# A decoder layer's ternary weights: the low halves of a row tile move from ScalarE to one product of GpSimd

## The chip, the cores and the metric

The kernel runs on one core of one Trainium2 chip. The metric is the device time of one execution in microseconds (us), as the median of several runs; lower is better. The engines are named as in the profile: PE (TensorE), ACT (ScalarE), DVE (VectorE), POOL (GpSimd), and SP (SyncE), whose queue issues all DMAs here.

## The reference

The layer is causal self-attention with ternary ("bitlinear") weights, causal cross-attention without weights, and a mixture of low-rank experts. Only the first part matters for the change:

```python
def _ternary_dequant(w):                       # w is 1024 x 1024, groups of 128 columns
    wg = w.reshape(O, g, GROUP_SIZE)
    scale = jnp.clip(jnp.mean(jnp.abs(wg), axis=-1, keepdims=True), EPS)
    wn = wg / scale
    q = jnp.where(wn > THRESHOLD, 1.0, jnp.where(wn < -THRESHOLD, -1.0, 0.0))
    return (q * scale).reshape(O, I)
q = split_heads(_bitlinear(x, w_q)); k = ...(x, w_k); v = ...(x, w_v)   # x: 16 x 256 x 1024
...
return _bitlinear(y, w_o)
```

Each of w_q, w_k, w_v and w_o is replaced by signs (-1, 0, 1) times one scale per row and group of 128 columns, and then used as the weight of a projection.

## The kernel before

The kernel has two halves, `self_attention` and `second_half`. The change lies in the first, and there in its beginning. Every float32 operand of a matrix product is split into two float16 halves, high and low (the rest), and the product is the sum of three products of halves. A weight is therefore kept as 15 blocks of 128 columns: eight high ones and seven low ones (a row's scales are first divided by a factor that makes the scale of group 0 exact in float16, so that group has no low half). `NWH` is 15.

The four weights are made ternary on the chip in 32 tiles of 128 rows, numbered n = 0 to 31 in the order of the table `made`. Tile n passes these stations:

- SP loads 128x1024 float32 into a stage (`load_weights`, L505).
- DVE (`ternary`, L949) sums magnitudes by group (L958, `asum`), works out bounds and scales in small instructions (L965 to L979, among them `bounds` and `scaleR`), multiplies the weights by an inverse bound into an integer `count` (L982), and clips it to the sign as float16 (L989, `sign`).
- POOL (`halves_of_scales`, L882) splits the eight scales of a row into `high` (L885) and `low` (L889).
- ACT (`scaled_rows`, L763) writes the tile's rows: 8 activations sign x scaleR, rounded to float16, and 7 activations sign x low, each 128x128, into `rows`.
- SP transposes the 15 blocks with one DMA into the weight (`transpose_weights`, L519); for w_o it takes two DMAs, the high blocks and the low blocks (L523).

`sign` and `rows` have two slots for the first 24 tiles (q, k, v) and one slot for the last 8 (w_o). So DVE writes sign n only when ACT has used sign n-2 (n-1 for w_o), and ACT writes rows n only when the DMA has read rows n-2 (n-1). The semaphore `halved` counts both halves of every tile.

Tiles 0 to 7 come first (the prologue). Then a hand-written pipeline runs in steps g, one pair of heads of one batch entry per step, 128 in the first half. Each engine walks the steps with a list of its own. Steps 0 to 3 hold three tiles each, steps 4 to 7 two, steps 8 to 11 one; later steps hold none. The tiles stand at fixed places k = 0, 1, 2 of a step's list (`tiles_at`). What matters of one step:

- PE: projections of q and k for step g (L71), scores of step g-1 (L87, L91), weighted sums of step g-2 (L118), and a piece of the value or output projection.
- ACT: `high_y` (L808), `projection` of step g from PSUM into `raw` (L818), tile k=0, high halves of values (L799), exponentials and high halves of the probabilities of g-1 (L108, L829), tile k=1, sometimes `high_tile` (L792), tile k=2.
- DVE: tile k=0, `rotated` (L1062 to L1074: the rotary embedding of g-1, five instructions that end in `qk`, for which PE waits), values by their factors (L1021), tile k=1, `maxima` of g-1 (L101), low halves of values (L1028), `normalised` of g-2 (L1078, L1082), tile k=2.
- POOL: scales of tile k=0, `low_y` (L899), scales of tile k=1, `low_probabilities` of g-1 (L905), sometimes `low_tile` (L894), scales of tile k=2.
- SP: loads and stores of x, `transpose_y` (L567), `swap` (L578: copies `raw` with its quarters exchanged for the rotation), and the weights' loads and transposes.

Every engine runs its list in order, so whoever waits holds up what stands behind it.

Of the kernel before, what the change touches and what calls it, by code (L numbers as in the profile page):

```python
# [13 lines left out]
ALU = mybir.AluOpType  # L14
# [3 lines left out]
P = 128  # L18
# [4 lines left out]
DT = D // P  # L23
# [142 lines left out]
def self_attention(nc, consts, banks, mats, rope_cos, rope_sin, x, scratch, queries,  # L166
# [192 lines left out]
    with st:  # L359
        def sem(name):  # L360
            return st.enter_context(nc.semaphore(name))
# [14 lines left out]
        counted = sem("counted")  # L376
        inverse_done = sem("inverse_done")
        signs = sem("signs")
        halved = sem("halved")
        wT_in = [sem(f"wT_in{p}") for p in range(2)]  # L380
        woT_in = [sem(f"woT_in{i}") for i in range(2)]
        a_loaded = [sem(f"a_loaded{k}") for k in range(ERT)]
# [96 lines left out]
        def _(sp):  # L479
# [28 lines left out]
            def transpose_weights(n):  # L508
                m, t = tiles[n]
                if n == NQKV:  # L510
                    for k in (1, 2):
                        sp.wait_ge(*weights_transposed(NQKV - k))
                after = n + NS if n < NQKV else n + (1 if n == 4 * DT - 2 else 2)
                if n < NQKV - NS or NQKV <= n < 4 * DT - 1 and n != 4 * DT - 3:
                    load_weights(after)
                to, rows = wT[m][:, :, bass.ts(t, P)], staged(n)[3]
                if n < NQKV:
                    sp.wait_ge(halved, 2 * n + 2)
                    sp.dma_start_transpose(to, rows).then_inc(weights_transposed(n)[0], 16)  # L519
                else:  # L520
                    for i, (first, end) in enumerate(((0, DT), (DT, NWH))):
                        sp.wait_ge(halved, 2 * n + i + 1)
                        sp.dma_start_transpose(to[:, first:end], rows[:, first * P:end * P]) \  # L523
                            .then_inc(half_transposed(n, i)[0], 16)

# [22 lines left out]

            def load_sum(m):
                if m == 0:  # L550
                    sp.wait_ge(halved, 2 * 4 * DT)
                sp.wait_ge(x_lo, split[before(("q", m))] + 1)
                sp.dma_start(tile(("q", m)), x_t[m]).then_inc(sum_loaded(m)[0], 16)

# [207 lines left out]
        def _(act):  # L762
            def scaled_rows(n):  # L763
                sign, rows = staged(n)[2:]
                act.wait_ge(signs, n + 1)
                act.wait_ge(low_done, n + 1)
                if 1 < n < NQKV:
                    act.wait_ge(*weights_transposed(n - 2))
                for i, scale in ((0, scaleR), (1, low)):
                    if n > NQKV:  # L770
                        act.wait_ge(*half_transposed(n - 1, i))
                    for g in range(i, NG):
                        last = act.activation(rows[:, bass.ts(half_tile(i, g), P)],
                                              sign[:, bass.ts(g, GROUP)], ACT.Copy,
                                              scale=scale[:, n % NS, g:g + 1])
                    last.then_inc(halved, 1)

            def high_ahead(c):
                act.wait_ge(j_ready, ready(("w", 0, c)))
# [93 lines left out]
        def _(pool):  # L873
# [8 lines left out]
            def halves_of_scales(n):  # L882
# [6 lines left out]
                pool.tensor_tensor(low[:, u, :], scaleR[:, u, :], high[:, u, :],  # L889
                                   ALU.subtract).then_inc(low_done, 1)  # L890

            def low_tile(c):
                pool.wait_ge(x_hi, split[c] + 1)
                pool.tensor_tensor(xh[:, 1], tile(c), xh[:, 0], ALU.subtract).then_inc(x_lo, 1)  # L894
# [21 lines left out]
            for n in range(len(made[-1])):  # L916
                if n < NT:
                    reciprocal_root(norms[n])
                halves_of_scales(n)
                if n == 2 * NT + 1:  # L920
                    pool.wait_ge(tables_in, 32)
                    for table in (cos, sin):
                        pool.tensor_scalar(table[:], table[:], 1.0 / W_SCALE, None, ALU.mult) \
                            .then_inc(tables_done, 1)
                if n < NT:
                    low_tile(norms[n])
                if n == 2 * NT:
                    reciprocal_root(norms[NT])
            for g in range(GEND):
                for n in tiles_at(g, 0):  # L930
                    halves_of_scales(n)
                if 0 <= g - SUMS - 1 < GP:
                    low_y(g - SUMS - 1)
                if g in stats_at:
                    reciprocal_root(stats_at[g])
                for n in tiles_at(g, 1):
                    halves_of_scales(n)
                if 0 <= g - SCORES < GP:
                    low_probabilities(g - SCORES)
                if g in split_at:  # L940
                    low_tile(split_at[g])
                for n in tiles_at(g, 2):
                    halves_of_scales(n)
                for n in range(NT) if g == GP + 1 else ():
                    low_first_values(n)

        @block.vector
        def _(dve):
            def ternary(n):  # L949
# [11 lines left out]
                if n == 0:  # L961
                    dve.wait_ge(zeroed, 5)
                if n >= NS:
                    dve.wait_ge(halved, 2 * (n - NS) + 2)
                dve.scalar_tensor_tensor(  # L965
                    bounds[:, u, 0:2], asum[:, u, :].unsqueeze(1).broadcast_to([P, 2, NG]),
                    SCALE_EPS * GROUP, parts.unsqueeze(2).broadcast_to([P, 2, NG]),
# [16 lines left out]
                                  .broadcast_to([P, NG, GROUP]), ALU.mult).then_inc(counted, 1)  # L984
                before = n - 2 if n < NQKV else n - 1
                if before >= 0 and n != NQKV:
                    dve.wait_ge(halved, 2 * before + 2)
                dve.wait_ge(counted, n + 1)
                dve.tensor_scalar(sign, count, -1.0, 1.0, ALU.max, ALU.min).then_inc(signs, 1)  # L989

# [823 lines left out]
```

## Time and profile before

| | us |
|---|---|
| median of 3 runs | 2278.14 (2277.64 to 2280.89) |
| the profiled execution, its own time | 2285.66 |
| its span, first to last instruction | 2283.4 |
| busy: PE, DVE, ACT, POOL | 2063.9, 1642.1, 1172.9, 975.8 |

The profiled execution lies 7.5 us above the median. In the span's 40 slices of 57 us, PE is busy 1, 6, 5, 7 and 8 tenths in the first five, and 9 tenths in almost every slice from there to the middle of the span; ACT is busy 6, 9, 7 and 6 tenths in the first four and 3 to 4 from there to the middle. The tiles of the change are all made in the first 250 us.

### The profile page before, as it was taken

What the parts mean: (1) busy time and instruction counts of PE and PEld (TensorE: products, weight loads), DVE (VectorE), ACT (ScalarE), POOL (GpSimd) and SP (SyncE); (2) the same over time, 40 slices, a digit from 0 to 9 for tenths busy, and PEclk for the clock granted to TensorE, in tenths of its full rate; (3) what the DMA queues carried; (4) which work ended last, traced back from release to release, by engine and by line L of the source; (5) the groups of instructions that cost most, each with busy time, mean ns of one, the idle gap of its engine ahead of it and who ended that gap; (6) DMA issues with size and microseconds to landing.
All of it is one profiled execution on the core that took longest, in us unless ns stands there. A gap on an engine that the chain in (4) does not pass through costs nothing. (4 is left out here: it accounts for less than half of the span.)

```text
span 2283.4 us, 52017 instructions
## 1 busy us (share of the span) xinstructions
PE 2063.9 (90%) x19320; PEld 1329.2 (58%) x19320; DVE 1642.1 (72%) x4595; ACT 1172.9 (51%) x3114; POOL 975.8 (43%) x919
## 2 busy tenths in 40 slices
PE   1657899999999999999999999997789899988978
PEld 1435566666666666666666666665345555554544
DVE  7877678777777777787777777766566667676664
ACT  6976434333433333333334334334677767686761
POOL 4333334334433333343343333433565656565651
PEclk9878999999999999999999999998899999999999
DMA  9977665665657666556556566568999999999862
GB/s 240 196 157 150 133 145 132 145 143 134 151 123 160 140 139 137 144 131 157 140 135 152 124 160 134 123 160 213 223 203 221 204 230 211 223 215 216 186 131 73
DMA packets 800572, 372.82 MB, mean 163 GB/s; under 512 B 746553, under 2 KB 746809, under 8 KB 800321
## 3 DMA queue, kind: packets, MB, share of 16 engines
q1 hardware_dynamic: 800320, 369.50, 71.1%
q8 instruction: 154, 2.52, 0.5%
q14 instruction: 98, 0.79, 0.1%
HBM read 104.11 MB, written 49.28 MB: 67 GB/s over the span
## 5 line engine op out<-in xcount | busy, mean ns | idle before, releaser
L108 ACT ACTIVATE prob<-prob,negmax 128x128 f32<-128x128 f32 (+1 forms) x1024 | 428.5, 444 | 175.0 <-DVE negmax L101 173.7
L905 POOL TENSOR_TENSOR halves<-prob,halves 128x384 f16<-128x384 f32 x256 | 239.7, 937 | 583.8 <-ACT halves L829 583.8
L71 PE MATMUL ps_j<-xT,wT 128*128 128x256 f16 x3634 | 416.6, 275 | 24.6 <-DMA wT<-rows_qkv 24.6
L101 DVE CUSTOM_DVE_ANT_0 prob<-ps_s,mask 128x128 f32<-128x128 f32 (+1 forms) x1024 | 304.3, 353 | 170.2 <-PE ps_s L91 170.0
L71 PEld LDWEIGHTS ps_j<-xT,wT 128*128 128x128 f16 x3634 | 359.0, 99 | 85.3 <-issue 24.8
L1062 DVE TENSOR_TENSOR raw<-raw,cos 128x512 f32<-128x512 f32 x128 | 140.4, 1097 | 249.7 <-DMA swp<-raw 249.7
L818 ACT ACTIVATE raw<-ps_j,factor_qk 128x256 f32<-128x256 f32 x158 | 66.2, 470 | 451.0 <-PE ps_j L71 451.0
L1582 POOL TENSOR_TENSOR halves<-prob,halves 128x768 f16<-128x768 f32 x128 | 210.7, 1646 | 174.1 <-ACT halves L1532 174.1
L71 PE MATMUL ps_t<-xT,wT 128*128 128x256 f16 x2254 | 255.5, 273 | 0.0
L71 PEld LDWEIGHTS ps_t<-xT,wT 128*128 128x128 f16 x2254 | 221.3, 98 | 36.4
L71 PE MATMUL ps_j<-wT,yT 128*128 128x512 f16 x897 | 205.4, 385 | 0.0
L71 PE MATMUL ps_j<-wT,xT 128*128 128x512 f16 x874 | 196.4, 381 | 0.0
L818 ACT ACTIVATE raw<-ps_t,factor_qk 128x256 f32<-128x256 f32 x98 | 41.1, 471 | 288.4 <-PE ps_t L71 288.4
L1064 DVE TENSOR_TENSOR swp<-swp,sin 128x512 f32<-128x512 f32 x128 | 172.4, 1347 | 0.0
L876 POOL TENSOR_TENSOR small<-small 128x1 f32<-128x1 f32 x62 | 34.4, 554 | 312.8 <-DVE small L1007 312.8
L71 PE MATMUL ps_t<-wT,xT 128*128 128x512 f16 x598 | 139.6, 391 | 7.6 <-DMA wT<-rows_qkv 7.6
L71 PEld LDWEIGHTS ps_j<-wT,yT 128*128 128x128 f16 x897 | 85.4, 99 | 98.2 <-issue 4.9
L899 POOL TENSOR_TENSOR yh<-y,yh 128x256 f16<-128x256 f32 x128 | 130.7, 1021 | 22.6 <-ACT yh L808 22.6
L71 PEld LDWEIGHTS ps_j<-wT,xT 128*128 128x128 f16 x874 | 83.4, 98 | 95.4 <-issue 2.1
L829 ACT ACTIVATE halves<-prob 128x384 f16<-128x384 f32 x256 | 133.8, 523 | 8.1
L71 PE MATMUL ps_t<-wT,yT 128*128 128x512 f16 x575 | 129.5, 381 | 0.0
L1532 ACT ACTIVATE halves<-prob 128x768 f16<-128x768 f32 x128 | 108.0, 843 | 37.4 <-DMA probT<-halves 34.0
(194 smaller groups left out, 3594.1 us busy)
## 6 DMA issues: line engine op xcount, KB each, us to landing
swp<-raw SPq DMA_DIRECT2D x512, 64.0 KB, 2.0
xin<-in_x SPq DMA_DIRECT2D x33, 512.0 KB, 4.4
kv_ahead<-in_ctx SPq DMA_DIRECT2D x16, 1024.0 KB, 6.3
x_kept<-after_self_attention SPq DMA_DIRECT2D x16, 1024.0 KB, 5.8
xres<-in_x SPq DMA_DIRECT2D x31, 512.0 KB, 4.3
after_self_attention<-xres SPq DMA_DIRECT2D x30, 512.0 KB, 3.3
queries<-q2T SPq DMA_DIRECT2D x30, 512.0 KB, 3.1
out<-x SPq DMA_DIRECT2D x10, 1024.0 KB, 5.0
```

Source lines behind the costliest of these rows:

```text
L71: last = pe.matmul(out, lhs(t[0], a), rhs(t[1], a), start=a == 0 and t is terms[0], stop=a == n_tiles - 1 and t == (0, 0))
L101: dve.tensor_tensor_reduce(scores[:, cols], bank[:, cols], hidden, scale, NO_SCORE, ALU.add, ALU.min, least[:, n:n + 1]).then_inc(done, 1)
L108: last = act.activation(prob[:, cols], prob[:, cols], ACT.Exp, scale=-1.0, bias=least[:, n:n + 1], accum_out=None if sums is None else sum ...
L818: last = act.activation(raw[:, g % 2, w], bank(("qk", g, 0))[:, bass.ts(w, T)], ACT.Copy, scale=factor_qk[:, w, t:t + 1])
L829: act.activation(halves[:, e, 0, :], prob[:, e], ACT.Copy) \
L876: pool.tensor_tensor(rstd[:], rstd[:], minus_half[:], ALU.pow).then_inc(ln_pow, 1)
L899: pool.tensor_tensor(yh[:, :, 1, pair], y[:, g % 2], yh[:, :, 0, pair], ALU.subtract).then_inc(y_lo, 1)
L905: pool.tensor_tensor(halves[:, e, 1, :], prob[:, e], halves[:, e, 0, :], ALU.subtract).then_inc(prob_lo, 1)
L1062: dve.tensor_tensor(z, z, cos[:].unsqueeze(1).broadcast_to([P, 2, T]), ALU.mult) \
L1064: dve.tensor_tensor(swp[:], swp[:], sin[:].unsqueeze(1).broadcast_to([P, 2, T]), ALU.mult).then_inc(sin_done, 1)
L1532: act.activation(halves[:, g % 2, :, 0, :], prob[:, g % 2], ACT.Copy) \
L1582: pool.tensor_tensor(halves[:, g % 2, :, 1, :], prob[:, g % 2], halves[:, g % 2, :, 0, :], ALU.subtract).then_inc(prob_lo, 1)
```

## The change

ACT writes only the eight high blocks of a tile. The seven low blocks are written by POOL in one instruction of 128x896 elements, the signs (float16) times `low`, which is repeated 128 times along a group. `halved` becomes two semaphores, one for each half, and whoever waited for a tile waits for both; for w_o each DMA waits for its own half. ACT no longer waits for the split of the scales; POOL now waits for the signs and for the DMA that read the rows slot. On POOL the product of a tile stands right behind the split of its scales.

```diff
-        halved = sem("halved")
+        halved = [sem(f"halved{i}") for i in range(2)]
...
                 if n < NQKV:
-                    sp.wait_ge(halved, 2 * n + 2)
+                    for i in range(2):
+                        sp.wait_ge(halved[i], n + 1)
                     sp.dma_start_transpose(to, rows).then_inc(weights_transposed(n)[0], 16)
                 else:
                     for i, (first, end) in enumerate(((0, DT), (DT, NWH))):
-                        sp.wait_ge(halved, 2 * n + i + 1)
+                        sp.wait_ge(halved[i], n + 1)
...
             def scaled_rows(n):
                 sign, rows = staged(n)[2:]
                 act.wait_ge(signs, n + 1)
-                act.wait_ge(low_done, n + 1)
                 if 1 < n < NQKV:
                     act.wait_ge(*weights_transposed(n - 2))
-                for i, scale in ((0, scaleR), (1, low)):
-                    if n > NQKV:
-                        act.wait_ge(*half_transposed(n - 1, i))
-                    for g in range(i, NG):
-                        last = act.activation(rows[:, bass.ts(half_tile(i, g), P)],
-                                              sign[:, bass.ts(g, GROUP)], ACT.Copy,
-                                              scale=scale[:, n % NS, g:g + 1])
-                    last.then_inc(halved, 1)
+                if n > NQKV:
+                    act.wait_ge(*half_transposed(n - 1, 0))
+                for g in range(NG):
+                    last = act.activation(rows[:, bass.ts(g, P)], sign[:, bass.ts(g, GROUP)],
+                                          ACT.Copy, scale=scaleR[:, n % NS, g:g + 1])
+                last.then_inc(halved[0], 1)
...
+            def low_rows(n):
+                sign, rows = staged(n)[2:]
+                pool.wait_ge(signs, n + 1)
+                pool.wait_ge(low_done, n + 1)
+                if 1 < n < NQKV:
+                    pool.wait_ge(*weights_transposed(n - 2))
+                if n > NQKV:
+                    pool.wait_ge(*half_transposed(n - 1, 1))
+                pool.tensor_tensor(
+                    rows[:, NG * P:].rearrange("p (g i) -> p g i", g=NG - 1),
+                    sign[:, GROUP:].rearrange("p (g i) -> p g i", g=NG - 1),
+                    low[:, n % NS, 1:].unsqueeze(2).broadcast_to([P, NG - 1, GROUP]),
+                    ALU.mult).then_inc(halved[1], 1)
...
                 halves_of_scales(n)
+                low_rows(n)
...
                 for n in tiles_at(g, 0):
                     halves_of_scales(n)
+                for n in tiles_at(g, 0):
+                    low_rows(n)
                 if 0 <= g - SUMS - 1 < GP:
                     low_y(g - SUMS - 1)
```

(The same call of `low_rows` follows the tiles k=1 and k=2; DVE's two waits on `halved` and SP's one in `load_sum` become waits on both semaphores.)

On POOL, step 1 of the pipeline before (tiles 11 and 12, the probabilities of step 0, tile 13; L885 and L889 split a tile's scales, L905 makes low halves of probabilities):

```order
L885 TENSOR_TENSOR high<-bounds,ratio 128x8
L889 TENSOR_TENSOR low<-scaleR,high 128x8
L885 TENSOR_TENSOR high<-bounds,ratio 128x8
L889 TENSOR_TENSOR low<-scaleR,high 128x8
L905 TENSOR_TENSOR halves<-prob,halves 128x384 x2
L885 TENSOR_TENSOR high<-bounds,ratio 128x8
L889 TENSOR_TENSOR low<-scaleR,high 128x8
```

And the same step of the changed kernel, where L900 is the new product and L919 is the old L905:

```order
L885 TENSOR_TENSOR high<-bounds,ratio 128x8
L889 TENSOR_TENSOR low<-scaleR,high 128x8
L900 TENSOR_TENSOR rows_qkv<-sign_qkv,low 128x896
L885 TENSOR_TENSOR high<-bounds,ratio 128x8
L889 TENSOR_TENSOR low<-scaleR,high 128x8
L900 TENSOR_TENSOR rows_qkv<-sign_qkv,low 128x896
L919 TENSOR_TENSOR halves<-prob,halves 128x384 x2
L885 TENSOR_TENSOR high<-bounds,ratio 128x8
L889 TENSOR_TENSOR low<-scaleR,high 128x8
L900 TENSOR_TENSOR rows_qkv<-sign_qkv,low 128x896
```

A product of 896 elements now stands behind every split, and two of them stand ahead of the low probabilities of a step with three tiles.

On POOL, steps 10 and 11 before (tiles 30 and 31 of w_o, `low_y` on L899, `low_tile` on L894):

```order
L885 TENSOR_TENSOR high<-bounds,ratio 128x8
L889 TENSOR_TENSOR low<-scaleR,high 128x8
L899 TENSOR_TENSOR yh<-y,yh 128x2x128
L905 TENSOR_TENSOR halves<-prob,halves 128x384 x2
L894 TENSOR_TENSOR xh<-xin,xh 128x1024
L885 TENSOR_TENSOR high<-bounds,ratio 128x8
L889 TENSOR_TENSOR low<-scaleR,high 128x8
L899 TENSOR_TENSOR yh<-y,yh 128x2x128
```

And in the changed kernel (L913 is the old L899, L908 the old L894):

```order
L885 TENSOR_TENSOR high<-bounds,ratio 128x8
L889 TENSOR_TENSOR low<-scaleR,high 128x8
L900 TENSOR_TENSOR rows_o<-sign_o,low 128x896
L913 TENSOR_TENSOR yh<-y,yh 128x2x128
L919 TENSOR_TENSOR halves<-prob,halves 128x384 x2
L908 TENSOR_TENSOR xh<-xin,xh 128x1024
L885 TENSOR_TENSOR high<-bounds,ratio 128x8
L889 TENSOR_TENSOR low<-scaleR,high 128x8
L900 TENSOR_TENSOR rows_o<-sign_o,low 128x896
L913 TENSOR_TENSOR yh<-y,yh 128x2x128
```

The product of tile 30 now stands ahead of the `low_y` of step 7, the last of batch entry 0.

On ACT, the end of step 5 and the start of step 6 before (the last high halves of probabilities, tile 23, `high_tile` on L792, `high_y`):

```order
L829 ACTIVATE halves<-prob 128x384
L773 ACTIVATE rows_qkv<-sign_qkv,scaleR 128x128 x8
L773 ACTIVATE rows_qkv<-sign_qkv,low 128x128 x7
L792 ACTIVATE xh<-xin 128x1024
L808 ACTIVATE yh<-y 128x2x128
```

And in the changed kernel:

```order
L829 ACTIVATE halves<-prob 128x384
L774 ACTIVATE rows_qkv<-sign_qkv,scaleR 128x128 x8
L792 ACTIVATE xh<-xin 128x1024
L808 ACTIVATE yh<-y 128x2x128
L818 ACTIVATE raw<-ps_j,factor_qk 128x256 x2
```

Seven activations less stand between the probabilities and `high_tile`, as in every tile.

## Rows read from the trace of the kernel before

**Rows 1.** Busy time by stretch (us): PE, PEld, DVE, ACT, POOL, then PEclk, DMA share, GB/s

```profile
0.00:67.60 67.60, 18.80 (x123) 13.72 (x123) 50.84 (x115) 48.71 (x156) 26.59 (x44) 1.00 0.91 230
67.60:138.80 71.20, 34.92 (x273) 24.42 (x274) 63.39 (x155) 61.91 (x198) 23.00 (x30) 0.72 0.98 202
...
262.00:400.00 138.00, 137.58 (x1227) 92.66 (x1226) 106.93 (x250) 54.77 (x125) 52.21 (x48) 1.00 0.57 131
```

**Rows 2.** Groups of ACT in the first 300 us: busy us, mean ns, idle before

```profile
L773 ACT ACTIVATE rows_qkv<-sign_qkv,scaleR 128x128 f16<-128x128 f16 x192 | 58.5, 388 | 14.8 <-DMA wT<-rows_qkv 10.7 <-POOL low L889 4.0
L773 ACT ACTIVATE rows_qkv<-sign_qkv,low 128x128 f16<-128x128 f16 x168 | 51.3, 388 | 0.0
```

**Rows 3.** DVE's waits, 0 to 67.6 us: total us, times, longest us

```profile
DVE sign_qkv L989 <- ACT rows_qkv L773: 7.0, 5, 3.7
```

**Rows 4.** DVE's waits, 67.6 to 138.8 us

```profile
DVE v L1028 <- ACT v L799: 1.7, 1, 1.7
DVE sign_qkv L989 <- ACT rows_qkv L773: 1.7, 3, 0.7
```

**Rows 5.** DVE's waits, 138.8 to 179.3 us

```profile
DVE v L1028 <- ACT v L799: 3.9, 1, 3.9
DVE asum L958 <- DMA stage_o<-in_L_attn_w_o: 3.6, 1, 3.6
DVE sign_o L989 <- ACT rows_o L773: 2.8, 1, 2.8
DVE ps_t L1021 <- ACT factor_v L838: 1.8, 1, 1.8
```

**Rows 6.** DVE's waits, 179.3 to 262 us

```profile
DVE asum L958 <- DMA stage_o<-in_L_attn_w_o: 10.6, 2, 7.0
DVE sign_o L989 <- ACT rows_o L773: 3.7, 2, 2.2
DVE v L1028 <- ACT v L799: 2.2, 1, 2.2
```

**Rows 7.** Timeline of POOL: start us, us, instruction, idle before

```profile
102.70 2.13 POOL L894 TENSOR_TENSOR xh<-xin,xh 128x1024 f16<-128x1024 f32 x1 [4.41 <-ACT xh L792]
...
132.83 0.67 POOL L899 TENSOR_TENSOR yh<-y,yh 128x256 f16<-128x256 f32 x1 [9.56 <-ACT yh L808]
```

**Rows 8.** Timeline of all engines: a product of POOL beside DVE's work, twice

```profile
11.67 2.12 POOL L894 TENSOR_TENSOR xh<-xin,xh 128x1024 f16<-128x1024 f32 x1 [1.83 <-ACT xh L792]
...
12.05 1.21 DVE L958 TENSOR_REDUCE asum<-stage_qkv 128x8 f32<-128x1024 f32 x1
13.29 0.53 DVE L965 SCALAR_TENSOR_TENSOR bounds<-asum,small 128x16 f32<-128x16 f32 x1
...
139.49 0.69 DVE L1062 TENSOR_TENSOR raw<-raw,cos 128x512 f32<-128x512 f32 x1 [0.70 <-DMA swp<-raw]
...
139.65 2.62 POOL L905 TENSOR_TENSOR halves<-prob,halves 128x384 f16<-128x384 f32 x2 [5.17 <-ACT halves L829]
...
140.10 1.40 DVE L1064 TENSOR_TENSOR swp<-swp,sin 128x512 f32<-128x512 f32 x1
```

**Rows 9.** The page's costliest groups: busy us, mean ns, idle before

```profile
L101 DVE CUSTOM_DVE_ANT_0 prob<-ps_s,mask 128x128 f32<-128x128 f32 (+1 forms) x1024 | 304.3, 353 | 170.2 <-PE ps_s L91 170.0
```

**Rows 10.** Timeline of ACT and SP in steps 5 and 6

```profile
163.03 1.04 ACT L792 ACTIVATE xh<-xin 128x1024 f16<-128x1024 f32 x1
...
173.51 0.52 SPq L505 DMA_DIRECT2D stage_o<-in_L_attn_w_o  x1
```

**Rows 11.** Timeline of POOL, SP and PE in steps 10 and 11

```profile
226.85 1.11 POOL L899 TENSOR_TENSOR yh<-y,yh 128x256 f16<-128x256 f32 x1
...
227.99 3.87 SPq L567 DMA_TRANSPOSE yT<-yh  x2
...
234.44 1.91 SPq L505 DMA_DIRECT2D stage_o<-in_L_attn_w_o  x1
...
247.49 0.34 PE L87 MATMUL ps_s<-qk 64*128 64x128 f16 x6 [4.04 <-DVE qk L1074]
```

More of the change, by code:

```diff
@@ L550, in load_sum @@
                 if m == 0:
-                    sp.wait_ge(halved, 2 * 4 * DT)
+                    for i in range(2):
+                        sp.wait_ge(halved[i], 4 * DT)
                 sp.wait_ge(x_lo, split[before(("q", m))] + 1)
@@ L937, in _ @@
                     halves_of_scales(n)
+                    low_rows(n)
                 if 0 <= g - SCORES < GP:
@@ L943, in _ @@
                     halves_of_scales(n)
+                    low_rows(n)
                 for n in range(NT) if g == GP + 1 else ():
@@ L963, in ternary @@
                 if n >= NS:
-                    dve.wait_ge(halved, 2 * (n - NS) + 2)
+                    for i in range(2):
+                        dve.wait_ge(halved[i], n - NS + 1)
                 dve.scalar_tensor_tensor(
@@ L986, in ternary @@
                 if before >= 0 and n != NQKV:
-                    dve.wait_ge(halved, 2 * before + 2)
+                    for i in range(2):
+                        dve.wait_ge(halved[i], before + 1)
                 dve.wait_ge(counted, n + 1)
```

## The prediction, made before the changed kernel was run

> **What bounds the kernel now.** First the busy time by stretch [rows 1]. From 262 us on PE is busy 137.6 of 138.0 us, so nothing this change touches can bound anything there. Before that PE is busy 18.8 of 67.6 us (prologue and step 0) and 34.9 of 71.2 (steps 1 to 4). A gain or loss is therefore a shift of the moment from which PE runs without gaps, about 247 us, where it waits 4.0 us for `qk` of DVE [rows 11], and everything behind moves by as much. In steps 1 to 4 DVE is busy 63.4 of 71.2 us, ACT 61.9, and the DMA share is 0.98 [rows 1]: three resources close to full at once, of which the change relieves one and loads another. Second, DVE's waits, because PE waits for DVE, in the same stretches [rows 3 to 6]. They show how much of DVE's time ACT holds: 7.0 us, then 3.4, then 8.5, then 5.9, some 25 us in all.
>
> **What ACT saves.** The low group is 168 + 56 activations; the 168 of the first 24 tiles are busy 51.3 us [rows 2], 0.305 us each since they overlap, so seven cost 2.1 us and eight 2.4. Every tile's rows are done 2.1 us sooner on ACT, if POOL is done by then. A wait of DVE on ACT can give back 2.1 us at most. The 4.0 us in which ACT waited for the split of the scales [rows 2] also go; they lay in one wait of ACT, beside which DVE worked, and I cost them at nothing.
>
> **What the product costs on POOL.** No row shows 128x896. POOL's products of two operands take 0.67 us for 256 elements and 2.13 for 1024 [rows 7], that is 1.90 ns an element and 0.18 us to start, so 896 take 1.89 us. Bounds: without the start 1.70 us; at the 2.62 ns an element of the short one 2.35 us. That an operand is repeated has no row, and I take 1.89. The Trainium skill, "GPSIMD Engine Reference", section "4.1 Engine selection", advises against this change: elementwise products of two tensors belong on VectorE, since GpSimd is about twice as slow. The 4497 ns for 2048 elements in section "3.1 Elementwise — side-by-side cycle accounting" make 1.97 us as an estimate for 896; by that figure each collision below would cost 0.08 us more and the forecast would move by under a microsecond. No row here has DVE do the same product.
>
> **What it costs DVE.** A product of POOL and some of DVE's instructions exclude each other. While POOL ran 2.12 us from 11.67, DVE's sum of magnitudes took its usual 1.21 us, but `bounds`, begun at 13.29, ended at 13.82, just after POOL's end at 13.79 [rows 8]. Later two products of POOL of 384 elements, 0.91 us each at the rate above, took 2.62 together beside the rotation, and L1064 took 1.40 us where L1062 just before took 0.69 [rows 8]: the two engines took turns, instruction by instruction. `maxima`, which reads PSUM and one tile of SBUF, means 353 ns over all its 1024 instructions of 128 and 256 elements [rows 9], which leaves no room for being held; I take it as free. So a product of 1.89 us delays DVE wherever DVE has the sum of `bounds`, `count`, `sign` or the rotation to do, and not beside the sum of magnitudes, `maxima` or work on PSUM.
>
> The product of tile n can start when sign n is written, and then DVE goes on with what its list has next. Three cases:
> - Next is another tile: the sum of magnitudes covers 1.24 us (12.05 to 13.29 [rows 8]); product and start end some 2.0 us after the sign. DVE loses 0.75 us.
> - Next is the rotation (tile k=0 of every step): its first instruction slips in, and the product then holds the other four. DVE loses 1.9 us.
> - Next is `maxima` (tile k=1): it covers the product, and DVE loses nothing.
>
> **The sum, as DVE's lateness at four points.**
> 1. At 67.6 us: tiles 2 to 10 are of the first kind, 9 x 0.75 = 6.8 us lost. ACT's waits of 7.0 us [rows 3] are given back where the sign itself is later. Net 0. (PE's first projection starts some 3 us sooner, since the transposes do; PE then waits longer for `qk`.)
> 2. At 138.8: four rotations, 7.6, and three changes from k=2 to k=0, 2.3; given back 1.7 + 1.7 [rows 4]. Net +6.5 us.
> 3. At 179.3: two more rotations, 3.8, so 10.3. But DVE idles here 3.9 + 3.6 + 2.8 + 1.8 = 12.1 us [rows 5], all of it on chains that do not begin with DVE. The last of them is the load of tile 26, issued at 173.51 because SP first had to transpose the x tile made at 163.03 behind tile 23 on ACT [rows 10]. That chain gets 2.1 us shorter by the seven activations and about as much longer because the probabilities ahead of them wait for a later `maxima`. Net 0: the lateness is absorbed, and tile 26 arrives when it did.
> 4. From there to 247: with one slot for w_o the product of tile n waits for the DMA of tile n-1, so in steps 7 and 8 it starts after the rotation. The sign that waited 2.2 us on ACT [rows 6] gives back 2.1. By step 9 the transpose is in time, and its rotation loses 1.9. In step 10 the rotation's loss falls into the 7.0 us that DVE waits for the load of tile 31 [rows 6]. That load, however, comes later: it stands behind the transposes of y on SP (227.99, then 234.44), which wait for the `low_y` that ended at 227.96 [rows 11]. The order on POOL now puts the product of tile 30 ahead of that `low_y`: 1.9 us and one instruction of DVE in between, 0.7, so +2.6. In step 11 the rotation loses 1.9 again.
>
> Together 0 + 0 - 2.1 + 1.9 + 2.6 + 1.9 = +4.3 us, rounded to +4.5. The profiled execution took 2285.7 us; the changed one would take 2290.2. The median of the runs lies 7.5 us lower, so I predict **2282.6 us**. A tile's three waits on two semaphores instead of one I cost at nothing: DVE and SP wait there anyway for the later half; with no such wait to hide it, a passed wait would be under the 0.1 us by which the starts of neighbouring instructions differ.
>
> **The rivals.**
> *ScalarE was the bound (faster).* If the products mostly fall beside the sum of magnitudes, `maxima` and DVE's own waits, DVE keeps what ACT gives back: with each wait capped at 2.1 us, 5.4 [rows 3], 3.4 [rows 4], 6.0 [rows 5] (its sign and the load behind it are one chain) and 5.7 [rows 6], 20.5 in all. About half would meet the DMAs, whose share was 0.91 and 0.98 [rows 1]: -12 us, **2266**. For it: ACT's 61.9 of 71.2 us. Against it: the rotation stands directly behind a sign in eleven steps. It decides if a product misses the rotation in more than half of the steps.
>
> *The lateness is not absorbed (much slower).* If a product takes 2.35 us, points 1 and 2 lose 0.46 more in each of 16 collisions, 7.4, so DVE comes to step 5 with 13.9 us. From 8.3 on (12.1 - 3.8) the idle time of steps 5 and 6 does not hold it: 5.6 us remain, and with point 4 at 5.5 the sum is +11; where the load of tile 26 is held up by late probabilities too, +14. I put it at +12, **2290**.
>
> *Nothing to be seen.* Points 1 to 3 cancel as above, and the two late collisions of point 4 fall into waits: **2278**. For it: 10.6 us of waits for the stage loads in that stretch [rows 6]. Against it: the last rotation, in step 11, has no wait behind it.
>
> **How the numbers follow.** A measurement of this kernel can tell about 0.2%, 4.6 us, from no change. The forecast (+2 to +9) gets 0.42, and as its value sits at that bound I split it, 0.22 slower and 0.20 the same. ScalarE as the bound gets 0.23, lateness that is not absorbed 0.22, nothing to be seen 0.13. That makes 0.23 faster, 0.33 the same, 0.44 slower. The range goes to -10 us, which takes in the upper half of the faster case, and to +17, which takes in nearly all of the slowest: 2268 to 2295.
>
> **What would show it.** In the changed profile: (a) POOL's 128x896 at 1.9 us where DVE leaves it alone, 32 times, and longer in the mean; (b) no low group on ACT, and ACT busy about 68 us less; (c) DVE's waits on ACT mostly gone before 138.8 us, but L1064 and L965 longer, and DVE not earlier at the rotations of steps 1 to 4, rather 4 to 8 us later; (d) the load of tile 26 and DVE's wait for it at about the same time; (e) the transposes of y 2 to 3 us later; (f) PE's last wait for `qk` near 252 us instead of 247. The step is wrong if DVE reaches the rotations of steps 1 to 4 earlier than before: then ACT held the pipeline and the exclusion cost little. It is also wrong if the shift at 247 us differs from the change in the total.

## The result, and the profile after

The changed kernel takes 2286.33 us as the median of 11 runs (2284.03 to 2291.1), the kernel before beside it 2278.14 (11 runs). The two medians are 8.2 us apart; the ratio over all these runs is 1.0029, with a 95% interval of 1.0019 to 1.004: slower by about 6.6 us. The profiled execution took 2288.66 us, 2.3 above its median; its span is 2286.5. Busy time moved as the change says: ACT 1172.9 to 1109.0 us, POOL 975.8 to 1038.4, and DVE, whose work did not change, 1642.1 to 1667.8.

Busy time by stretch of the changed kernel, with the columns of [rows 1]:

```profile
0.00:67.60 67.60, 19.70 (x123) 14.14 (x123) 59.87 (x116) 30.34 (x92) 45.59 (x53) 1.00 0.90 237
67.60:138.80 71.20, 38.75 (x292) 26.28 (x293) 66.47 (x147) 39.58 (x118) 46.52 (x45) 0.74 0.91 203
138.80:179.30 40.50, 27.44 (x202) 16.87 (x200) 36.01 (x75) 23.09 (x66) 22.41 (x21) 0.79 0.61 121
179.30:262.00 82.70, 55.77 (x458) 38.44 (x456) 62.13 (x134) 35.14 (x97) 38.68 (x37) 0.81 0.70 146
```

Against [rows 1], ACT (fourth busy column) is busy 39.6 instead of 61.9 us in steps 1 to 4, and DVE (third) is busy 3 to 9 us more in each of the two stretches up to 138.8, with 116 and 147 instructions instead of 115 and 155: time in which it is held.

The new groups of POOL and of ACT in the first 300 us (busy us, mean ns, idle before):

```profile
L900 POOL TENSOR_TENSOR rows_qkv<-sign_qkv,low 128x896 f16<-128x896 f16 x24 | 44.0, 1834 | 16.1 <-DMA wT<-rows_qkv 9.6 <-DVE sign_qkv L1010 4.2
...
L900 POOL TENSOR_TENSOR rows_o<-sign_o,low 128x896 f16<-128x896 f16 x8 | 15.1, 1893 | 24.9 <-DMA wT<-rows_o 24.3
```

```profile
L774 ACT ACTIVATE rows_qkv<-sign_qkv,scaleR 128x128 f16<-128x128 f16 x192 | 58.4, 388 | 30.5 <-DMA wT<-rows_qkv 19.0 <-DVE sign_qkv L1010 11.5
```

For w_o POOL stands idle 24.3 us ahead of its eight products, until a DMA has read the rows of the tile before. And the low group of ACT [rows 2] is gone; what is left of ACT waits for DMAs and for DVE.

DVE's waits from 179.3 to 262 us, which answer to [rows 6]:

```profile
DVE asum L977 <- DMA stage_o<-in_L_attn_w_o: 8.4, 2, 7.5
DVE v L1049 <- ACT v L799: 4.8, 1, 4.8
DVE sign_o L1010 <- POOL rows_o L900: 3.3, 2, 1.6
```

The wait for ACT's `v`, 2.2 us before, is now 4.8, although ACT has half as much to do; and where the sign waited for ACT it waits for POOL. PE's last wait for `qk` ends 5.0 us later than in [rows 11], near the 252 us that were forecast:

```profile
252.53 0.50 PE L87 MATMUL ps_s<-qk 64*128 64x128 f16 x6 [5.97 <-DVE qk L1095]
```

**Two collisions.** Timeline of DVE and POOL at the end of step 2 and the start of step 3 (start us, us, instruction):

```profile
103.22 1.21 DVE L977 TENSOR_REDUCE asum<-stage_qkv 128x8 f32<-128x1024 f32 x1
...
103.78 1.68 POOL L900 TENSOR_TENSOR rows_qkv<-sign_qkv,low 128x896 f16<-128x896 f16 x1
104.46 1.02 DVE L985 SCALAR_TENSOR_TENSOR bounds<-asum,small 128x16 f32<-128x16 f32 x1
...
107.82 0.69 DVE L1083 TENSOR_TENSOR raw<-raw,cos 128x512 f32<-128x512 f32 x1
...
108.09 1.95 POOL L900 TENSOR_TENSOR rows_qkv<-sign_qkv,low 128x896 f16<-128x896 f16 x1
108.43 2.16 DVE L1085 TENSOR_TENSOR swp<-swp,sin 128x512 f32<-128x512 f32 x1
110.01 1.11 POOL L913 TENSOR_TENSOR yh<-y,yh 128x256 f16<-128x256 f32 x1
110.63 1.04 DVE L1089 TENSOR_TENSOR raw<-raw,swp 128x512 f32<-128x512 f32 x1
```

The sum of magnitudes keeps its 1.21 us beside a product, and `bounds` behind it (0.17 alone) ends at 105.48, just after the product. The product at 108.09 costs the rotation 1.48 us in L1085 (0.68 alone) and, with `low_y` behind it, 0.35 in L1089. Forecast were 0.75 and 1.9; the trace has 0.85 and 1.83. The Trainium skill, "SBUF — State Buffer", section "Who interferes with whom", says the same: a reduction never meets GpSimd, an instruction of DVE with two operands in SBUF does, and the one that comes second is blocked for the whole of the other. These rows agree with it (1.21 us beside a product, and 2.16 behind one).

**The queue.** Timeline of step 7 (tiles 26 and 27), all engines:

```profile
194.66 0.52 ACT L829 ACTIVATE halves<-prob 128x384 f16<-128x384 f32 x1
...
196.64 2.40 POOL L900 TENSOR_TENSOR rows_o<-sign_o,low 128x896 f16<-128x896 f16 x1 [3.79 <-DMA wT<-rows_o]
199.01 1.96 POOL L919 TENSOR_TENSOR halves<-prob,halves 128x384 f16<-128x384 f32 x2
...
200.99 1.40 SPq L590 DMA_TRANSPOSE probT<-halves  x1
203.06 3.92 SPq L525 DMA_TRANSPOSE wT<-rows_o  x2
...
208.30 2.44 ACT L774 ACTIVATE rows_o<-sign_o,scaleR 128x128 f16<-128x128 f16 x8 [9.03 <-DMA wT<-rows_o]
...
211.26 0.69 DVE L1049 TENSOR_TENSOR v<-ps_j,v 128x512 f16<-128x512 f32 x1 [4.80 <-ACT v L799]
```

ACT has both high halves of the probabilities done at 195.2 us. POOL makes their low halves (L919) only from 199.0, for the product of tile 27 stands ahead, and that waits until 196.6 for the DMA that reads the rows of tile 26. So SP issues the probabilities' transpose at 200.99, and behind it, in order, that of tile 27; so ACT starts the rows of tile 28 at 208.30 and `v` behind them; and for `v` DVE waits. In the kernel before POOL began 0.1 us after ACT had made the first high half:

```profile
196.09 0.52 ACT L829 ACTIVATE halves<-prob 128x384 f16<-128x384 f32 x1
...
196.69 0.92 POOL L905 TENSOR_TENSOR halves<-prob,halves 128x384 f16<-128x384 f32 x1 [1.96 <-ACT halves L829]
...
198.88 1.40 SPq L587 DMA_TRANSPOSE probT<-halves  x1
```

### The profile page after: what moved, and what is told of

Its sections match the earlier page's. It is cut to its first block and busy times, and to the rows that moved or that the text cites. A ratio compares the mean times of both kernels' runs of the same rounds, so it can differ in the third digit from the quotient of the medians.

```text
span 2286.5 us, 51878 instructions
## 1 busy us (share of the span) xinstructions
PE 2064.0 (90%) x19320; PEld 1329.4 (58%) x19320; DVE 1667.8 (73%) x4595; ACT 1109.0 (49%) x2890; POOL 1038.4 (45%) x951
## 5 line engine op out<-in xcount | busy, mean ns | idle before, releaser
L919 POOL TENSOR_TENSOR halves<-prob,halves 128x384 f16<-128x384 f32 x256 | 238.7, 933 | 546.1 <-ACT halves L829 545.6
L101 DVE CUSTOM_DVE_ANT_0 prob<-ps_s,mask 128x128 f32<-128x128 f32 (+1 forms) x1024 | 304.3, 353 | 169.9 <-PE ps_s L91 169.5
L1083 DVE TENSOR_TENSOR raw<-raw,cos 128x512 f32<-128x512 f32 x128 | 134.1, 1048 | 247.6 <-DMA swp<-raw 247.6
L1085 DVE TENSOR_TENSOR swp<-swp,sin 128x512 f32<-128x512 f32 x128 | 186.8, 1459 | 0.0
L913 POOL TENSOR_TENSOR yh<-y,yh 128x256 f16<-128x256 f32 x128 | 131.3, 1026 | 2.9 <-ACT yh L808 2.9
```

Of the source, the lines that this page charges most:

```text
L101: dve.tensor_tensor_reduce(scores[:, cols], bank[:, cols], hidden, scale, NO_SCORE, ALU.add, ALU.min, least[:, n:n + 1]).then_inc(done, 1)
L913: pool.tensor_tensor(yh[:, :, 1, pair], y[:, g % 2], yh[:, :, 0, pair], ALU.subtract).then_inc(y_lo, 1)
L919: pool.tensor_tensor(halves[:, e, 1, :], prob[:, e], halves[:, e, 0, :], ALU.subtract).then_inc(prob_lo, 1)
L1083: dve.tensor_tensor(z, z, cos[:].unsqueeze(1).broadcast_to([P, 2, T]), ALU.mult) \
L1085: dve.tensor_tensor(swp[:], swp[:], sin[:].unsqueeze(1).broadcast_to([P, 2, T]), ALU.mult).then_inc(sin_done, 1)
```

## The experiments

Theory A, formed on this trace: the loss is made in steps 6 to 11, by the queue on POOL. Theory B: it is made in all steps, by the holding of DVE. Five marks of each profiled execution, in us, and the times; "before, again" is the kernel before in a second profiled execution. A step's rotation is that of its heads, which DVE makes within the next step's list. The mark that counts is the last: when DVE has `qk` of step 10 done, for which PE waits last.

| kernel | sums of tile 8 | rotation of step 4 | sums of tile 24 | sums of tile 26 | qk of step 10 | median | ratio to before (95%) |
|---|---|---|---|---|---|---|---|
| before | 46.4 | 139.5 | 157.5 | 179.2 | 247.4 | 2278.14 | |
| before, again | 45.0 | 138.2 | 156.4 | 178.1 | 245.0 | 2274.89 (one run) | |
| the change | 48.5 | 142.5 | 154.8 | 173.5 | 252.5 | 2286.33 | 1.0029 (1.0019 to 1.004) |
| 1 q, k, v on POOL | 48.8 | 143.3 | 155.7 | 173.7 | 242.9 | 2276.33 | 0.9986 (0.9975 to 0.9997) |
| 2 w_o on POOL | 45.1 | 136.4 | 152.7 | 173.5 | 251.9 | 2288.55 | 1.0039 (1.0024 to 1.0053) |
| 3 nearly no product | 44.9 | 134.0 | 146.6 | 164.8 | 235.9 | 2270.32 | 0.9962 (0.9948 to 0.9975) |
| 4 idle product | 52.3 | 147.7 | 159.9 | 178.6 | 249.5 | 2284.62 | 1.0028 (1.0017 to 1.0038) |
| 5 wait moved | 45.0 | 136.4 | 152.3 | 173.1 | 241.5 | 2278.13 | 0.9995 (0.9985 to 1.0004) |
| 6 products behind | 49.2 | 143.0 | 155.4 | 174.6 | 244.5 | 2279.09 | 0.9996 (0.9986 to 1.0005) |
| 7 first tiles on ACT | 48.7 | 139.2 | 150.2 | 168.1 | 238.2 | 2272.55 | 0.9966 (0.9952 to 0.998) |
| 8 and the prologue | 45.9 | 141.0 | 152.0 | 169.9 | 239.7 | 2273.88 | 0.9977 (0.9968 to 0.9986) |
| 9 second tiles alone | 46.9 | 140.2 | 154.1 | 172.2 | 241.4 | 2276.19 | 0.9988 (0.9977 to 0.9999) |
| 10 after the rotation | 48.7 | 139.1 | 150.6 | 168.9 | 238.1 | 2271.21 | 0.995 (0.9931 to 0.9968) |
| 7, timed again | 49.2 | 139.7 | 150.7 | 168.8 | 238.2 | 2270.91 | 0.9954 (0.9937 to 0.9972) |

The two profiles of the kernel before differ by 1.1 to 1.5 us from tile 8 on and by 2.5 at the last mark; smaller differences of marks are read as nothing. Time after the last mark differs too: own time less mark is 2030 to 2038 us in these executions. The medians of several runs less the marks are 2031 to 2037 us, while the marks go from 235.9 to 252.5: so most of what parts these kernels is made ahead of the last mark.

### 1 and 2: which tiles lose

The change with the low halves of one part of the tiles back on ACT (1: w_o's, n >= NQKV; 2: those of q, k and v):

```diff
     # scaled_rows, ACT
                 last.then_inc(halved[0], 1)
+                if n >= NQKV:            # in 2: n < NQKV
+                    act.wait_ge(low_done, n + 1)
...
+                    for g in range(1, NG):
+                        last = act.activation(rows[:, bass.ts(half_tile(1, g), P)], ...,
+                                              scale=low[:, n % NS, g:g + 1])
+                    last.then_inc(halved[1], 1)
     # low_rows, POOL
+                if n >= NQKV:            # in 2: n < NQKV
+                    return
```

> GpSimd makes the low halves of the first 24 tiles alone; those of w_o's eight stay on ScalarE. Theory A (the loss is made in steps 6 to 11, where the product of a w_o tile waits on GpSimd for a transpose to land and the probabilities queue behind it): up to the load of tile 26 all as in the changed kernel (its sum of magnitudes near 173.5 us, 5.7 earlier than before), the later loss of 10.7 us mostly gone, PE's last wait for qk ends 1 to 5 us earlier than in the kernel before (251.5), ratio to the kernel before 0.998 to 1.000. Theory B (the products of all tiles cost by holding VectorE in the rotations): the loss is spread over all steps, PE's last wait ends 2 to 4 us later than before, ratio 1.001 to 1.002.

> The reverse: GpSimd makes the low halves of w_o's eight tiles alone, those of the first 24 stay on ScalarE. Theory A: tile 26 comes as before (sum of magnitudes near 179), and then the same 10.7 us are lost, some of it hidden in the waits for the stage loads: PE's last wait for qk ends 6 to 11 us later than before, ratio 1.003 to 1.005. Theory B: 1 to 3 us later, ratio 1.000 to 1.0015.

Both ratios came out as theory A had them. The two parts add up: 0.9986 and 1.0039 are -3.2 and +8.9 us of 2280, together +5.7, where the change has +6.6. The whole loss is w_o's, and theory B falls as an account of the total. Run 2's marks are not all as expected. Tile 26 came at 173.5 us, not near 179 as expected, with all of q, k and v on ACT: something else in the change brings it forward (run 5). And the last mark is 4.5 us later than in the first profile of before (6.9 against the second), where 6 to 11 were expected. The small gain of run 1 is not shown to be the product's: run 5 has no product at all on POOL and reaches the last mark no later than run 1 (241.5 and 242.9), and the intervals of the two ratios overlap.

### 3 and 4: what the relief is worth, and what the exclusion costs

The product's price without ACT's relief, as an idle product beside the kernel before, has no result: its tiles need 1792 bytes of each partition of SBUF, the memory that the engines work in, and 96 were left. Runs 3 and 4 come at it from the other side.

Run 3 cuts the product to one element of a group (it leaves out nearly all low halves). Run 4 has the same cut, and adds for the first 24 tiles a product of full size whose result nobody uses:

```diff
     # low_rows, POOL
+                size = GROUP if n in (0, 1, NQKV) else 1
                 pool.tensor_tensor(rows[...][:, :, :size], sign[...][:, :, :size], ...)
+                if n < NQKV:             # in 4 only
+                    pool.tensor_tensor(last_set[3][:, :D - P]..., last_set[3][:, D - P:2 * (D - P)]...,
+                                       ones..., ALU.mult).then_inc(idle, 1)
```

> The changed kernel with GpSimd's product cut to the first element of each group, but for tiles 0, 1 and 24 (so nearly all low halves are left out): what ScalarE's relief gives when GpSimd takes no time. If ScalarE's time held the pipeline up: PE's last wait for qk ends 10 to 20 us earlier than before, ratio 0.991 to 0.996. Rival (DMAs and VectorE hold it up as well, share 0.91 to 0.98): 2 to 6 us earlier, ratio 0.997 to 0.999.

> The kernel with nearly no product (which left out nearly all low halves), and beside it, for the first 24 tiles, a product of the full size whose result nobody waits for, on tiles that nobody else uses. It takes GpSimd's time and excludes VectorE, and delays no row. Between the kernel with nearly no product and the changed one, the sum of magnitudes of tile 24 moved from 146.6 to 154.8 us and sign 13 from 78.0 to 80.5. If exclusion makes this: tile 24 near 153 to 155, the rotations of steps 1 to 4 later than with nearly no product by 1 to 9 us, growing. Rival (what costs is that the low half of the rows is ready later): tile 24 near 147 to 149.

Run 3: the relief of ACT alone (with the moved wait of run 5 in it) is worth 9 to 11.5 us at the last mark against the two profiles of before, at the lower end of what the first theory said, and 0.9962 in time, between the two. Against run 5, which has the moved wait alone (241.5), it is worth 5.6 us. So ACT did hold the pipeline up. From 235.9 to 252.5 us the product gives back 16.6: 7.0 with the first 24 tiles (242.9 in run 1, where ACT makes w_o's low halves again), the rest with w_o.

Run 4: a product whose result nobody uses is enough, and no late row is needed. The run does not part the holding of DVE from the time that the product takes in POOL's list. From tile 8 to tile 24 the kernel takes 107.7 us, where it takes 101.7 with nearly no product and 106.3 in the change. (Tile 24 itself came at 159.9, later than the 153 to 155 expected. Tile 8 is late already, 3.8 us behind the change: in the prologue tiles 0 and 1 have both products, and every later tile a short one besides.)

### 5: the wait that the change drops in passing

```diff
     # scaled_rows of the kernel before
-                act.wait_ge(low_done, n + 1)
...
                 for i, scale in ((0, scaleR), (1, low)):
+                    if i:
+                        act.wait_ge(low_done, n + 1)
```

> The kernel before; only ScalarE's wait for the split of the scales moves from ahead of the high group to ahead of the low group, as the change does in passing. In the run with w_o alone on GpSimd, tile 26 came at 173.5 instead of 179.2 although ScalarE made all halves of the first 24 tiles. If that wait did it: tile 26's sum of magnitudes near 173 to 175, PE's last wait for qk ends 3 to 6 us earlier than before, ratio 0.9975 to 0.999. Rival (one profiled execution differs from another that much): tile 26 near 179, ratio 0.9995 to 1.0005.

> The kernel before, unchanged, profiled once more: how far one execution's profile differs from another's up to the moment from which TensorE runs without gaps. With ScalarE's wait moved, VectorE's last qk was done at 241.5 us where the kernel before had 247.4, and the times hardly differed. If that came from the execution: qk of step 10 now done at 243 to 246 us, tile 26's sum of magnitudes nearer 175. If it came from the wait: 247 to 248 and 179 again.

Tile 26 came at 173.1 us, against 179.2 and 178.1: the wait made that, as the two profiles of before agree to 1.2 us there. (At the last mark they do not, 247.4 and 245.0.) Here it is, in the kernel before and with the wait moved; the split of tile 16's scales stood on POOL behind `low_tile` (102.70 us [rows 7]), which waits for ACT's `xh`:

```profile
106.65 2.44 ACT L773 ACTIVATE rows_qkv<-sign_qkv,scaleR 128x128 f16<-128x128 f16 x8 [4.03 <-POOL low L889]
```

```profile
101.52 2.44 ACT L774 ACTIVATE rows_qkv<-sign_qkv,scaleR 128x128 f16<-128x128 f16 x8
105.36 2.15 ACT L774 ACTIVATE rows_qkv<-sign_qkv,low 128x128 f16<-128x128 f16 x7 [1.39 <-POOL low L890]
```

The lead does not end with ACT's next idle time, for it passes to others: PE's wait for a transposed weight ends at 132.67 us instead of 138.13, and ACT, which waits 4 to 5 us for PE's projection after that in both kernels, comes to the `xh` of step 5 at 157.76 us instead of 163.03 [rows 10]. For that `xh` SP holds back the load of tile 26. At the last mark 3.5 to 5.9 us are left. In time they do not show: 0.9995, whose interval allows -3.4 to +0.9 us. How much of the lead the rest of the kernel keeps stays open.

### 6: the queue

The change with w_o's products moved behind what others wait for on POOL:

```diff
                 for n in tiles_at(g, 0):
-                    low_rows(n)
+                    if n < NQKV:
+                        low_rows(n)
                 if 0 <= g - SUMS - 1 < GP:
                     low_y(g - SUMS - 1)
+                for n in tiles_at(g, 0):
+                    if n >= NQKV:
+                        low_rows(n)
...
                 # the same for k=1, behind low_probabilities(g - SCORES)
```

> The changed kernel; GpSimd's products of w_o's eight tiles stand behind low_y (the step's first tile) and behind the low probabilities (its second). If the queue on GpSimd makes the late loss: the transpose of the probabilities of step 7 is issued near 197 instead of 201 us, the transposes of y some 2 us earlier relative to sign 30, PE's last wait for qk ends 3 to 6 us earlier than in the changed kernel (252.5), ratio to before 1.000 to 1.0015. Rival (the holding of VectorE makes it, and the product falls elsewhere on it now): within 1 us of the changed kernel, ratio 1.002 to 1.004.

0.9996 where the change has 1.0029: the loss is gone. The last mark comes 8.0 us earlier than in the change, where 3 to 6 were expected. POOL and SP of this run in step 7:

```profile
190.84 0.92 POOL L919 TENSOR_TENSOR halves<-prob,halves 128x384 f16<-128x384 f32 x1 [1.96 <-ACT halves L829]
...
195.87 1.68 POOL L900 TENSOR_TENSOR rows_o<-sign_o,low 128x896 f16<-128x896 f16 x1 [2.87 <-DMA wT<-rows_o]
```

```profile
193.77 1.42 SPq L590 DMA_TRANSPOSE probT<-halves  x1
```

The low probabilities no longer wait, their transpose goes out 7.2 us earlier, at 193.8, and tile 29 is reached 32.6 us after tile 26 (207.19 less 174.57) instead of 39.0 (212.49 less 173.50); before it was 32.9. From there to the last mark it takes 37.3 us, the change 40.0, the kernel before 35.3. The rotations in steps 9 to 11 are not what parts run 6 from the change: in both, each takes 5.4 us from the start of the sign to the end of `qk` instead of 4.0. What run 6 gains is the place of `low_y`: y's transposes start 1.59 us after the start of sign 30, as they did before, and in the change 3.67. Run 6, with an instruction of the rotation held beside the product, and then the change:

```profile
223.32 0.43 DVE L1018 TENSOR_SCALAR sign_o<-count_o 128x1024 f16<-128x1024 int16 x1
...
224.91 3.90 SPq L570 DMA_TRANSPOSE yT<-yh  x2
...
225.46 2.05 DVE L1097 TENSOR_TENSOR raw<-raw,swp 128x512 f32<-128x512 f32 x1
```

```profile
228.17 0.43 DVE L1010 TENSOR_SCALAR sign_o<-count_o 128x1024 f16<-128x1024 int16 x1
...
231.84 4.11 SPq L570 DMA_TRANSPOSE yT<-yh  x2
```

### 7 to 10: keeping the product off the rotation

From run 1 (w_o on ACT). Run 7 also leaves the first tile of each step to ACT, run 8 the prologue too, run 9 all but the second tile of a step. Run 10 keeps the first tile's product on POOL, but holds it until the rotation is done.

```diff
     # 7, 8 and 9: who makes tile n's low half (ACT if true), with a count of its own
+    def on_act(n):
+        return n >= NQKV or any(n in tiles_at(g, 0) for g in range(6))
+        # 8: ... or n < len(made[-1])
+        # 9: n >= NQKV or not any(n in tiles_at(g, 1) for g in range(6))
     # 10, POOL's list of a step
                 for n in tiles_at(g, 0):
+                    if 1 <= g <= 5:
+                        pool.wait_ge(qk_done, g)
                     low_rows(n)
```

> Low halves by GpSimd only for the tiles that no rotation follows (0 to 7 and the second and third tile of each step up to tile 23); those of the first tile of each step and of w_o's stay on ScalarE. If the rotation is where the product costs: rotations of steps 1 to 4 2 to 6 us earlier than in the changed kernel (step 4: 142.5 to 137 to 140), PE's last wait for qk ends 5 to 9 us earlier than before, ratio 0.996 to 0.998. Rival (ScalarE's relief and exclusion weigh the same in every tile): between the kernel before and the one with q, k and v on GpSimd, ratio 0.9986 to 0.9995.

> As the kernel with the first tile of each step on ScalarE, and also the eight tiles of the prologue on ScalarE: GpSimd makes the low halves of the second and third tile of steps 0 to 5 alone. In the prologue the products made tile 8 come at 48.6 us where it came at 45.0 with all halves on ScalarE. If that is lost by exclusion there: tile 8 at 45 to 46, qk of step 10 done 2 to 4 us earlier than in that kernel (238.2), ratio to before 0.9945 to 0.996. Rival (the lead is eaten by VectorE's waits for loads and transposes later): ratio 0.996 to 0.9975.

> GpSimd makes the low halves of the second tile of steps 0 to 5 alone (six tiles), behind whose sign VectorE goes on with maxima, which reads PSUM; all others are on ScalarE. If only the product beside maxima costs VectorE nothing and ScalarE's relief is worth most where it is needed once a step: ratio 0.9955 to 0.9975. If ScalarE's relief counts tile by tile: worse than with the third tiles on GpSimd as well, 0.9975 to 0.999.

> As the kernel with q, k and v on GpSimd and w_o on ScalarE (0.9986), but the product of the first tile of steps 1 to 5 waits until the step's rotation is done, so that none of it falls beside the rotation. If the rotation alone makes the difference between that kernel and the one with these tiles on ScalarE (0.9966): rotations of steps 1 to 4 at 84 to 85, 105 to 106, 123 to 125 and 138 to 140 us, qk of step 10 done at 238 to 240 us, ratio 0.996 to 0.9975. Rival (the product then holds the next tile's sums and its transpose comes later, so the loss only moves): step 4 at 141 to 144, ratio 0.998 to 0.9995.

> The kernel with the first tile of each step and w_o's on ScalarE, unchanged, timed again, for it is the fastest so far that computes everything and five fast runs are few. If its lead is its own: ratio 0.996 to 0.9975, qk of step 10 done at 237 to 240 us. Rival (the first reading was a lucky one, and it stands where the kernel with the prologue on ScalarE too does): 0.9975 to 0.9985, qk near 240.

Runs 7 and 10 take two ways to the same end, and reach it at the same mark, 238.2 and 238.1 us, 4.7 before run 1. Run 10 differs from run 1 in that one wait, so of the 7.0 us above about 4.7 are the rotations'. The rotation's second instruction, over 67.6 to 179.3 us, in the change and in run 10:

```profile
L1085 DVE TENSOR_TENSOR swp<-swp,sin 128x512 f32<-128x512 f32 x6 | 10.5, 1744 | 0.0
```

```profile
L1098 DVE TENSOR_TENSOR swp<-swp,sin 128x512 f32<-128x512 f32 x7 | 6.7, 955 | 0.0
```

A mean of 1744 ns against 955; 802 in the kernel before. In run 10 six of the seven take 0.68 us, and one 2.61 beside `low_tile`.

Run 8 is a miss: tile 8 comes at 45.9, as expected, but `qk` of step 10 at 239.7, where 234 to 236 were expected. The lead of 2.8 us is lost again before the rotation of step 0: up to 67.6 us DVE waits 7.4 us for ACT's rows in run 8, and not at all in run 7. So the prologue's low halves, put back on ACT, gain nothing: ACT then holds DVE for longer than POOL's products did. Run 9 (0.9988) is not told from run 8: the intervals overlap and the last marks are 1.7 us apart. Whether the product is worth its price in the third tiles stays open.

Runs 7 and 10 beat both kernels: 2272.55, 2270.91 and 2271.21 us. The moved wait, which they have too, does not make that: run 5, timed in the same comparison as run 7's 2272.55, took 2278.13. In the last comparison the kernel before itself stood at 2284.6, against 2278 to 2280 in the others, so its ratios of 0.995 flatter; 0.9966 is the safer reading of run 7, and run 10's median over the 2279.29 us of that comparison would be 0.9965, an estimate. Which of 7 and 10 is faster these runs do not tell.

## Why the prediction was right, and where its steps were not

The time was forecast at 2282.6 us, with +4.5 from a sum of four points; it is 2286.33, a ratio that says +6.6, inside the range of 2268 to 2295 and on the side given the highest chance. PE's last wait moved to 252.5 us, as (f) had it, and its shift of 5.0 us (7.5 against the second profile) agrees with the +6.6 of the total as far as two profiles can tell. But two of the four points were wrong, with opposite signs: -5.7 us up to tile 26 and +10.7 from there on, where 0 and +4.3 were forecast. That the sum came out is in good part luck: the delay that was priced at nothing and the queue that was not seen nearly cancel.

| DVE's lateness (us) | forecast | against before | against before, again |
|---|---|---|---|
| 1, rotation of step 0 | 0 | -1.5 | -0.1 |
| 2, rotation of step 4 | +6.5 | +3.0 | +4.3 |
| 3, tile 26 | 0 | -5.7 | -4.6 |
| 4, qk of step 10 | +4.3 | +5.0 | +7.5 |

- **The product** was taken at 1.89 us (1.70 to 2.35). Alone it takes 1.68, so the lower bound was too high. The estimate by the Trainium skill, "GPSIMD Engine Reference", section "3.1 Elementwise — side-by-side cycle accounting", 1.97, lies further off; the measurement decides.
- **A collision** was priced somewhat high: the four rotations of point 2 lost 1.49, 1.51, 1.83 and 1.36 us, together 6.2 (7.6); at `bounds` the case above lost 0.85 (0.75), and the sum of magnitudes nothing. Point 2 was of the right sign and too large by 2 to 3.5 us. By (c) DVE was to reach the rotations of steps 1 to 4 later by 4 to 8 us. It reached the last two 1.4 to 4.2 us later, but the first two at 65.97 and 85.14 us, 0.1 to 1.5 earlier than in the two profiles of before. Half of the sign by which the step was to be wrong came: DVE's 7.0 us of waits for ACT up to 67.6 us [rows 3] are gone, and they had paid for the exclusion up to there.
- **Point 3 failed.** The step was ACT's wait of 4.0 us for the split of the scales, "beside which DVE worked", costed at nothing. DVE was covered, but ACT was not: the delay went from its rows at 106.65 us over the transposes and PE's projections to `xh` at 163.03 [rows 10], to SP and to the load of tile 26, which in the change is issued at 168.79 instead of 173.51: (d) said the same time. Moving that wait alone brings tile 26 forward by 5 to 6 us (run 5). In the change this hides what the products cost up to there.
- **Point 4 failed by more.** That the product of a w_o tile waits for the DMA of the tile before was seen, and used only to let products start after the rotation. What stands behind that wait on POOL was looked at for tile 30, where `low_y` stands there, but not for tile 27, where it is the low probabilities: 6 us between tiles 26 and 29, which run 6 takes away. The other items of the point were about right: the rotations in steps 9 and 11 cost 1.4 us each (1.9), and y's transposes behind the product of tile 30, 2.1 us later behind sign 30 than before ([rows 11]; 2.6 forecast), 1.9 at tile 31. With the 6 us they make up 10.7 of the way from -5.7 to +5.0.
- **The rivals.** "ScalarE was the bound" named a true half: relieved, the pipeline gains 9 to 11.5 us (run 3). It was to decide if products missed the rotation; made to miss it, with w_o on ACT, they give 0.995 to 0.997 (runs 7 and 10). "The lateness is not absorbed" forecast 2290, near the time, by a mechanism that was not there: at tile 26 DVE was early. "Nothing to be seen" is ruled out by the interval of the ratio.

Of the advice of the Trainium skill, "GPSIMD Engine Reference", section "4.1 Engine selection", against elementwise products on this engine: the section compares with VectorE, and no run here has VectorE make the product. Taken from ScalarE, all 32 products lost time (1.0029), and 18 of them, kept mostly off the rotations, gained some (0.9966).

## What to carry to other kernels

Moving work to an idle engine adds its waits to that engine's list, and everything behind them waits too: for each new wait, read off what stands next on that engine and who needs it, tile by tile, and put the new work behind it. Price the exclusion of GpSimd and VectorE by what VectorE does next; beside a reduction it costs only what sticks out behind it (0.85 us here). A wait on an engine that is close to full is not free because another engine is busy meanwhile: follow the delay to whoever waits for that engine.

## What was not expected of the hardware

The hold works both ways, and on the smallest instructions. POOL's split of eight scales takes 0.20 us alone and 1.11 beside DVE's multiplication by the inverse bounds: begun at 106.29 us, it ended at 107.40, just behind the multiplication (106.12 to 107.34):

```profile
106.12 1.22 DVE L1002 TENSOR_TENSOR count_qkv<-stage_qkv,bounds 128x1024 int16<-128x1024 f32 x1
106.29 1.11 POOL L885 TENSOR_TENSOR high<-bounds,ratio 128x8 f16<-128x8 f32 x1 [0.83 <-DVE scaleR L999]
```

So here the one that starts first holds the other, and over the 32 tiles of the change the split takes 0.92 us in the mean, mostly waiting. And a product of float16 and a repeated float32 operand of 896 elements takes 1.68 us on POOL, no more an element (1.88 ns) than the 2.13 us of 1024 elements of other types in [rows 7] (2.08): no cost of the repetition shows.
